# Expert biases as three bf16 pieces times ones, in a mixture-of-experts kernel on one core

## The chip, the cores and the metric

The program runs on one core of a Trainium2 chip. The metric is device time in microseconds (us); lower is better. A core has TensorE (PE in the profile; PEld is its weight-load side), VectorE (DVE), ScalarE (ACT), GpSimd (POOL) and SyncE (SP), whose queue issues DMAs; ACT and POOL issue DMAs as well. The profile comes from one profiled execution.

## The reference

`x` has 32 sequences of 256 tokens of 128 numbers (8192 tokens). A linear recurrence with a residual and a layer norm comes first, then a mixture of experts with a residual and a layer norm:

```python
x = layernorm(x + recurrence(x, a_params, B_w, C_w, D))
probs = softmax(x @ router_w + router_b)             # 8 experts
topk_probs, topk_idx = top_k(probs, 2)
weights = zeros.at[token, topk_idx].add(topk_probs)  # 8 weights a token, two of them not zero
shared = gelu(x @ sw1 + sb1) @ sw2 + sb2             # 128 -> 256 -> 128
h1 = gelu(einsum('td,edh->teh', x, rw1) + rb1)
expert = einsum('teh,ehd->ted', h1, rw2) + rb2       # rb2 has 8 x 128 numbers
x = layernorm(x + shared + einsum('ted,te->td', expert, weights))
```

All of it is f32. The change concerns where `sb2` (128 numbers) and `rb2` (8 x 128) are added.

## The kernel before, in words

Tokens are worked on in 64 tiles of 128, 16 groups of four tiles, 8 pairs of groups. The instruction order of each engine is written out by hand, with semaphores between them.

The **first half** is a pipeline over groups. Step `i` turns the recurrence into products and scans for group `i` (`to_state` on PE, `rotated` on DVE, `from_state` on PE), takes the mean and variance of group `i-1` (`moments` on DVE, `inverse_root` on POOL, `normalise` on ACT), transposes the rows of group `i-2` (`turned_rows`), computes router logits of group `i-3` (`logits`), and for a pair of groups chooses two experts (`choose`), their weights (`weigh`), and the place of each token in a list ordered by pair of experts (`ranks`, `slotted`). `ranks` is the kernel's one use of bf16 products: one of 252 columns (line 559) and eight of 224, 196 and so on down to 28 (line 561), 1260 in all; `logits` (line 550) has f32 products of 8 columns. From step 6 on (`LAG`), group `i-6` gets the shared expert, in two units of two tiles: `shared_first(v)`, a GELU on ACT (`shared_hidden`), and `shared_second(v)`, whose result DVE adds to the row (`summed`). POOL then scatters the rows of the group to DRAM by their place (`scatter`, one indirect DMA a tile). After the last step the remaining shared units follow one another on PE, among the last router work and the building of a block table on DVE and PE.

In the kernel before, `shared_second` also adds the biases. `weigh` writes the 9 weights of each token (8 experts and a one) into `w9`; once a pair of groups `turned_weights` transposes them on PE, `weight_columns` copies them to `w9T` on ACT, and in each tile a third f32 product (line 604) multiplies the 72 rows of `w9T` by a table `rb9` that is zero except for the 9 bias rows of that tile:

```python
for b in range(HB):
    mm(o, hsb[v % 2][:, b, t * P:(t + 1) * P], s2[:, b, :], start=b == 0, stop=False)
last = mm(o, w9T[j % 2][:, :], rb9[:, v % 4 * 2 + t, :], start=False, stop=True)
```

`rb9` is cleared by POOL and filled by sixteen small loads on SP's queue, behind the expert weights and ahead of the fifth input group. SP also copies weights into a DRAM table of pairs of experts.

The **second half** runs 78 turns (`MB`) of 128 rows on PE: 37 blocks (`FULL`) that hold one pair of experts each, 14 turns of extras, and 27 blocks (`REST`) of left rows. A turn has two experts; each has a first layer (line 743), a GELU on ACT (line 1009) and a second layer (line 767), two f32 products of 128 columns in each layer. One f32 product is two passes in the profile, so a turn is sixteen passes; the blocks' rows are first transposed on PE (lines 725 and 728). DVE multiplies each second layer by the token's weight and adds it to the row (lines 1468 and 1474), takes mean and variance, POOL the root (line 862), DVE normalises (line 1499), POOL writes the row by an indirect DMA (line 866). The left rows are gathered by POOL (line 871), the first one for turn 10, after all scatters have landed. A turn's experts come from a table by registers (`bass.ds(experts[k], 1)`), except in the extras, where they are constants.

Of the kernel before, what the change touches and what calls it, by code (L numbers as in the profile page):

```python
# [8 lines left out]
BF16 = mybir.dt.bfloat16  # L9
# [111 lines left out]
CHOICE_TURN = 2  # L121
BASES, MAPS, SMALL, BIG = 2, 2, 6,  2 + 2 * E + 2 * PT

# [55 lines left out]
def build(nc, consts, tables, u, a_params, B_w, C_w, D, router_w, router_b, sw1, sb1, sw2, sb2, rw1, rb1, rw2, rb2, out):  # L179
# [6 lines left out]
    with ExitStack() as ctx:  # L186
# [21 lines left out]
        def routing(name, rows=P):  # L208
# [27 lines left out]
        b1r = sb("b1r", [(E + 1) * HB, P])  # L236
        rb9 = sb("rb9", [PT * M9, PT, P])

# [23 lines left out]
        wt = sb("wt", [P, 2, PT, E])  # L262
        w9 = sb("w9", [P, PT, M9])
        w9T = [sb(f"w9T{i}", [PT * M9, P]) for i in range(2)]
        rc = sb("rc", [P, 6, PT])
# [45 lines left out]
            sem(n) for n in ("stats", "aggr", "mv_sb", "pow_sb", "rstd_sb", "x1_sb", "x1T_ps", "x1T_sb", "pre_sb"))  # L311
        lg_ps, lg_sb, lgs_sb, ex_sb, route, bins_sb, w9_sb, w9T_ps, w9T_sb, meta_sb = (
            sem(n) for n in ("lg_ps", "lg_sb", "lgs_sb", "ex_sb", "route", "bins_sb", "w9_sb", "w9T_ps", "w9T_sb", "meta_sb"))
        rank_ps, rank_sb, hrank_sb, slots_sb, slot_sb = (
# [41 lines left out]
        def sums_of(g, t):  # L356

            return r_bank(g)[:, t * P:(t + 1) * P] if g < FRONT else pay[:, g * TPG + t, X_AT:X_AT + P]

        LATE = (NG - LAG + 1) // 2  # L360

        def w9T_bank(j):

            return (ps_b2 if j >= LATE else ps_x1T)[0:PT * M9, 0:P]

# [39 lines left out]
        def _(sp):  # L405
# [18 lines left out]
            for dst, src in small:  # L424
                sp.dma_start(dst, src).then_inc(small_in, 16)
            load(2)
            load(3)
            big = [(s1[:, :], sw1), (s2[:, :, :], sw2.rearrange("(b h) d -> h b d", b=HB))]
            for e in range(E):
                big.append((wall[:, e, 0:HID], rw1[e]))  # L430
                big.append((w2all[:, e, :, :], rw2[e].rearrange("(b h) d -> h b d", b=HB)))
            assert len(big) + 2 * PT == BIG
            for dst, src in big:
                sp.dma_start(dst, src).then_inc(w_in, 16)
            sp.wait_ge(set_pool, 1)
            for t in range(PT):
                sp.dma_start(rb9[t * M9:t * M9 + E, t, :], rb2).then_inc(w_in, 16)
                sp.dma_start(rb9[t * M9 + E:(t + 1) * M9, t, :], sb2.rearrange("(o d) -> o d", o=1)).then_inc(w_in, 16)
            sp.wait_ge(w_in, BIG * 16)
# [37 lines left out]
        def _(pe):  # L477
# [50 lines left out]
            def turned_rows(g):  # L528
                pe.wait_ge(x1_sb, g + 1)
                if g == 0:  # L530
                    pe.wait_ge(set_act, 4)
                reused(pe, x1T_sb, g)
                reused(pe, w9T_sb, min((g + 2 - LAG) // 2 + 1, LATE))
                for t in range(TPG):
                    last = pe.transpose(ps_x1T[:, t * P:(t + 1) * P], pay[:, g * TPG + t, X_AT:X_AT + P], ident)  # L535
                last.then_inc(x1T_ps, 1)
# [27 lines left out]

            def turned_weights(j):
                pe.wait_ge(w9_sb, j + 1)
                if j >= LATE:
                    pe.wait_ge(z_sb, NG)
                    pe.wait_ge(w9T_sb, j)
                else:  # L570
                    pe.wait_ge(x1T_sb, 2 * j + LAG - 2)
                pe.transpose(w9T_bank(j), w9[:, :, :].rearrange("p t e -> p (t e)"), ident).then_inc(w9T_ps, 1)

            def shared_first(v):
# [15 lines left out]
            def shared_second(v):  # L590
                g, j = v // 2, v // 4
                pe.wait_ge(sh_sb, v + 1)
                pe.wait_ge(w9T_sb, j + 1)
                if v == 0:
                    pe.wait_ge(x1_sb, 5)
                if g == NG - 4:
                    pe.wait_ge(pre_sb, NG - FRONT)
                elif v % 2 == 0:
                    reused(pe, xs_sb, g - 1 if g > NG - 4 else g)
                for t in range(2):  # L600
                    o = sy_bank(v)[:, (v % 2 * 2 + t) * P:(v % 2 * 2 + t + 1) * P]
                    for b in range(HB):
                        mm(o, hsb[v % 2][:, b, t * P:(t + 1) * P], s2[:, b, :], start=b == 0, stop=False)  # L603
                    last = mm(o, w9T[j % 2][:, :], rb9[:, v % 4 * 2 + t, :], start=False, stop=True)  # L604
                last.then_inc(sy_ps, 1)
# [24 lines left out]
            for i in range(-1, NG - 1):  # L630
                s = group(i, LAG)
                if group(i, 0) is not None:
                    to_state(i)
                if i == 0:
                    output_maps()
                if s is not None:
                    shared_first(2 * s)
                inputs(i + 1)
                if i == LAG:
                    ranks(0)  # L640
                if group(i, 1) is not None:
                    from_state(i - 1)
                if s is not None:
                    if s % 2 == 0:
                        turned_weights(s // 2)
                    shared_first(2 * s + 1)
                    shared_second(2 * s)
                if group(i, 3) is not None:
                    logits(i - 3)
                if i % 2 and i > 5:  # L650
                    ranks((i - 5) // 2)
                if s is not None:
                    shared_second(2 * s + 1)
                if group(i, 2) is not None:
                    turned_rows(i - 2)
# [11 lines left out]
            from_state(NG - 1)  # L667
            turned_weights(NP - 3)
            turned_rows(NG - 3)
# [17 lines left out]
            shared_first(2 * s + 7)  # L687
            turned_weights(NP - 2)
            logits(NG - 2)
# [12 lines left out]
            shared_first(2 * s + 11)  # L702
            turned_weights(NP - 1)
            shared_first(2 * s + 12)
# [41 lines left out]
            def second_layer(m, experts):  # L746
# [9 lines left out]
                if CHOICE_TURN <= m < CHOICE_TURN + 2:  # L756
                    pe.wait_ge(choice_sb, 1)
                    mm(more[:, 0:REST * E], onesf[:, :], choice[:, m - CHOICE_TURN, :, :].rearrange("p j e -> p (j e)"),
                       start=True, stop=True)
                for k in range(2):  # L760
                    pe.wait_ge(h_sb, 2 * m + k + 1)
                    for b in range(HB):
                        if extras(m):
                            w = w2all[:, experts[k], b, :]
                        else:
                            w = w2all[:, bass.ds(experts[k], 1), b, :].rearrange("p o d -> p (o d)")
                        last = mm(ps_y[v][:, k * P:(k + 1) * P], hid[v][:, k, b, :], w, start=b == 0, stop=b == HB - 1)  # L767
                last.then_inc(y_ps, 1)
# [30 lines left out]
        def _(pool):  # L799
            pool.memset(rb9[:, :, :], 0.0).then_inc(set_pool, 1)  # L800
            pool.memset(half[:, :], -0.5)
            pool.memset(x1T[:, T:], 0.0)
# [8 lines left out]
            pool.memset(lgx[:, :, E + 1], 0.0)  # L811
            pool.memset(w9[:, :, E], 1.0)
            pool.memset(pay[:, 0:NT, G_AT + E:ROW], 0.0).then_inc(set_pool, 1)
# [6 lines left out]
            pool.tensor_copy(carry[:, 0, :], routing("start"))  # L820
            pool.tensor_copy(before[:, :], routing("before")).then_inc(set_pool, 1)

            def skipped(g):
# [15 lines left out]
            def scatter(g):  # L839
# [3 lines left out]
                for t in range(g * TPG, (g + 1) * TPG):  # L843
                    pool.indirect_dma_start(rows_d, bass.IndirectOffsetOnAxis(ap=sidx[:, t:t + 1], axis=0),  # L844
                                            row(t).bitcast(I32), None).then_inc(scattered if g < 2 * FIRST else scattered_last, 16)

            for i in STEPS:
                if group(i, LAG + 1) is not None and i < NG - 1:
# [41 lines left out]
        def _(act):  # L890
# [40 lines left out]

            def weight_columns(j):
                act.wait_ge(w9T_ps, j + 1)
                reused(act, sy_ps, 4 * (j - 1))
                act.copy(w9T[j % 2][:, :], w9T_bank(j)).then_inc(w9T_sb, 1)

            def exponents(j):
# [4 lines left out]
            for i in range(-1, NG - 1):  # L942
# [8 lines left out]
                if s is not None:  # L951
                    if s % 2 == 0:
                        weight_columns(s // 2)
                    shared_hidden(2 * s + 1)
# [9 lines left out]
            shared_hidden(2 * s + 2)  # L964
            weight_columns(NP - 3)
            normalise(NG - 2)
# [11 lines left out]

            weight_columns(NP - 2)
            shared_hidden(2 * s + 7)  # L980
# [5 lines left out]

            weight_columns(NP - 1)
            shared_hidden(2 * s + 11)
# [31 lines left out]
        def _(dve):  # L1020
# [160 lines left out]
            def weigh(j):  # L1181
# [10 lines left out]
                dve.wait_ge(route, k)  # L1192
                reused(dve, w9T_ps, j)
                TT(wt[:, 0, :, :], hot[:, 0, :, :], over_e(w12[:, :, 1]), ALU.mult)
# [6 lines left out]
                dve.wait_ge(route, k)  # L1201
                TT(w9[:, :, 0:E], wt[:, 0, :, :], wt[:, 1, :, :], ALU.add).then_inc(w9_sb, 1)
                yield
                TT(pay[:, tiles, G_AT:G_AT + E], wt[:, 0, :, :], wt[:, 1, :, :], ALU.add)
# [346 lines left out]
```

## Time and profile before

| what | value |
|---|---|
| median of 3 runs | 347.97 us (345.96 to 348.68) |
| profiled execution | 345.73 us, of which its span is 343.9 us |
| PE busy | 326.3 us, 95% of the span |
| PE weight loads busy | 300.0 us, 87% |
| DVE, ACT, POOL busy | 256.6, 194.2, 213.5 us |
| mean granted clock of PE | 0.988 |

Busy time is a sum over stages with different limits. Matmuls overlap in the pipe, so a pass's own duration (about 275 ns) is longer than the distance from one to the next; distances are read from the starts or from the chain of waits, which counts each instruction until the next one on it begins. A bracket such as `[0.81 <-PE bank L508]` is the idle time of the engine ahead of that instruction and what ended it.

### The profile page before, as it was taken

The numbers are of one execution on the slowest core, as the hardware profiler recorded it, in microseconds if no ns is written. First come the engines' busy times: TensorE is split into PE (matmuls) and PEld (weight loads), VectorE is DVE, ScalarE is ACT, GpSimd is POOL, SyncE is SP. The second block draws the span as 40 slices with busy tenths as digits, with TensorE's granted clock in tenths as the row PEclk, the third lists the DMA queues.
The fourth block names the chain that finished last, engine by engine and source line by source line (L and its number), as shares of the span: only waits on it lengthen the run. The fifth ranks groups of instructions, "written<-read, shape, count | busy, mean of one in ns | idle before, by whom it ended". The sixth has DMA issues, their size and how long they took to land.

```text
span 343.9 us, 9087 instructions
## 1 busy us (share of the span) xinstructions
PE 326.3 (95%) x2566; PEld 300.0 (87%) x2566; DVE 256.6 (75%) x994; ACT 194.2 (56%) x548; POOL 213.5 (62%) x242
## 2 busy tenths in 40 slices
PE   4999979999999999999999999999999999999990
PEld 3568868988888898899998899999999999999990
DVE  4998994998989899887767666656666644666782
ACT  2224444557455475748364567777775666666650
POOL 3112123577676757257776467777887776577786
PEclk9999998999999999999999999999999999999997
DMA  6939994122221111002378989999864114576311
GB/s 160 288 112 311 304 310 130 66 86 92 79 74 59 65 65 62 8 35 95 115 237 248 313 261 321 309 284 308 265 178 125 54 48 118 172 192 187 109 41 38
DMA packets 42146, 54.38 MB, mean 158 GB/s; under 512 B 5434, under 2 KB 29844, under 8 KB 42100
## 3 DMA queue, kind: packets, MB, share of 16 engines
q1 hardware_dynamic: 35316, 36.80, 37.6%
q0 software_dynamic: 6416, 16.88, 13.8%
q8 instruction: 24, 0.39, 0.5%
q14 instruction: 22, 0.18, 0.2%
q10 hardware_dynamic: 368, 0.13, 0.1%
HBM read 33.28 MB, written 20.50 MB: 156 GB/s over the span
## 4 chain that ended last, share of the span: by engine, by line
PE 75%; DVE 8%; POOL 7%; issue 4%; DMA 4%; ACT 2%; ACTq 0%; POOLq 0%; DVEq 0%
PE bank L767 16%; PE bank L743 16%; PE bank L603 8%; PE bank L586 8%; PE bank L604 4%; PE bank L507 3%; PE bank L550 3%; PE bank L508 3%; POOL out_dram L866 3%; PE bank L523 3%; PE bank L522 3%; POOL slot_rows L844 2%; PE bank L535 2%; DMA slot_rows<-pay,sidx 1%; PE bank L498 1%
## 5 line engine op out<-in xcount | busy, mean ns | idle before, releaser
L1009 ACT ACTIVATE hid<-bank,wb 128x128 f32<-128x128 f32 x256 | 73.0, 368 | 24.1 <-PE bank L743 20.6
L767 PE MATMUL bank<-w2all,hid 128*128 (+1 forms) x624 | 83.0, 276 | 0.1
L844 POOL DMA_INDIRECT slot_rows<-pay,sidx x64 | 66.8, 1044 | 23.2 <-issue 17.5
L767 PEld LDWEIGHTS bank<-w2all,hid 128*128 128x128 f32 x624 | 75.9, 192 | 1.2 <-issue 1.0
L866 POOL DMA_INDIRECT out_dram<-pay x64 | 63.5, 992 | 18.4 <-issue 15.2
L743 PE MATMUL bank<-x1T,wb 128*128 128x128 f32 x512 | 67.8, 276 | 0.0
L743 PEld LDWEIGHTS bank<-x1T,wb 128*128 128x128 f32 x512 | 62.2, 192 | 0.2 <-issue 0.2
L835 POOL TENSOR_TENSOR rstd<-ve,half 128x4 f32<-128x4 f32 x16 | 17.5, 1093 | 57.8 <-DVE nm L1112 57.8
L603 PE MATMUL bank<-s,hsb 128*128 128x128 f32 x256 | 41.0, 283 | 0.0
L603 PEld LDWEIGHTS bank<-s,hsb 128*128 128x128 f32 x256 | 35.9, 196 | 1.4 <-issue 0.3
L1468 DVE SCALAR_TENSOR_TENSOR pay<-bank,pay 128x128 f32<-128x128 f32 (+1 forms) x51 | 17.8, 348 | 24.5 <-PE bank L767 24.1
L586 PE MATMUL bank<-x1T,s 128*128 128x256 f32 x128 | 34.0, 389 | 1.8 <-ACT hsb L929 1.8
L929 ACT ACTIVATE hsb<-bank,sb1c 128x256 f32<-128x256 f32 x64 | 26.7, 468 | 15.7 <-PE bank L586 12.5
L871 POOL DMA_INDIRECT pay<-slot_rows,gidx x27 | 26.3, 973 | 12.4 <-issue 7.4
L920 ACT ACTIVATE pay<-pay,nbias,rstd 128x128 f32<-128x128 f32 x40 | 16.5, 482 | 30.0 <-POOL nbias L837 30.0
L586 PEld LDWEIGHTS bank<-x1T,s 128*128 128x128 f32 x128 | 22.8, 192 | 8.7 <-issue 4.8
L1499 DVE TENSOR_SCALAR pay<-pay,mvb,rstdb 128x128 f32<-128x128 f32 x64 | 23.2, 363 | 7.3 <-POOL rstdb L862 7.3
L604 PE MATMUL bank<-rb,w9T 72*128 72x128 f32 x128 | 25.1, 277 | 0.0
L522 PE MATMUL bank<-m1T,hc 128*128 128x128 f32 x128 | 24.8, 276 | 0.0
L523 PE MATMUL bank<-m2T,hs 128*128 128x128 f32 x128 | 24.8, 275 | 0.0
L862 POOL TENSOR_TENSOR rstdb<-veb,half 128x2 f32<-128x2 f32 (+2 forms) x24 | 19.8, 825 | 7.4 <-DVE veb L1493 6.9
L1474 DVE SCALAR_TENSOR_TENSOR pay<-bank,pay 128x128 f32<-128x128 f32 (+1 forms) x51 | 16.9, 332 | 7.6 <-DVE pay L1468 6.3
(201 smaller groups left out, 618.7 us busy)
## 6 DMA issues: line engine op xcount, KB each, us to landing
wb<-pair_weights SPq DMA_DIRECT2D x64, 258.0 KB, 3.9
pay<-slot_rows SPq DMA_DIRECT2D x37, 136.0 KB, 3.9
xg<-in_L_attn_u_dram SPq DMA_DIRECT2D x16, 256.0 KB, 3.9
pair_weights<-wall SPq DMA_DIRECT2D x2, 903.0 KB, 8.0
pair_weights<-wall SPq DMA_DIRECT2D x2, 774.0 KB, 11.1
pair_weights<-wall SPq DMA_DIRECT2D x2, 645.0 KB, 9.9
pair_weights<-wall SPq DMA_DIRECT2D x2, 516.0 KB, 8.8
wall<-in_L_ffn_rw_dram SPq DMA_DIRECT2D x8, 128.0 KB
```

Of the source, the lines that this page charges most:

```text
L522: mm(ps_r[:, c], hc[g % 2][:, c], m1T[:, :], start=True, stop=False)
L523: last = mm(ps_r[:, c], hs[g % 2][:, c], m2T[:, :], start=False, stop=g >= FRONT)
L586: last = mm(ps_sh[:, b * 2 * P:(b + 1) * 2 * P], s1[:, b * P:(b + 1) * P], x1T[:, v * 2 * P:(v + 1) * 2 * P], start=True, stop=True)
L603: mm(o, hsb[v % 2][:, b, t * P:(t + 1) * P], s2[:, b, :], start=b == 0, stop=False)
L604: last = mm(o, w9T[j % 2][:, :], rb9[:, v % 4 * 2 + t, :], start=False, stop=True)
L743: last = mm(ps_h[v][k][:, b * P:(b + 1) * P], w[:, b * P:(b + 1) * P], columns[k], start=True, stop=True)
L767: last = mm(ps_y[v][:, k * P:(k + 1) * P], hid[v][:, k, b, :], w, start=b == 0, stop=b == HB - 1)
L844: pool.indirect_dma_start(rows_d, bass.IndirectOffsetOnAxis(ap=sidx[:, t:t + 1], axis=0), row(t).bitcast(I32), None).then_inc(scattered if ...
L866: pool.indirect_dma_start(out_d, bass.IndirectOffsetOnAxis(ap=row(n)[:, I_AT:I_AT + 1].bitcast(U32), axis=0), summand(n), None).then_inc(y ...
L871: pool.indirect_dma_start(row(FULL + j).bitcast(I32), None, rows_d, bass.IndirectOffsetOnAxis(ap=gidx[:, j:j + 1], axis=0)).then_inc(tail_ ...
L929: last = act.activation(hsb[v % 2][:, b, :], ps_sh[:, b * 2 * P:(b + 1) * 2 * P], ACT.Gelu, bias=sb1c[:, b:b + 1])
L1009: last = act.activation(hid[v][:, k, b, :], ps_h[v][k][:, b * P:(b + 1) * P], ACT.Gelu, bias=w[:, HID + b:HID + b + 1])
```

## The change

The biases no longer go through weights. Each bias row is split into three bf16 pieces whose sum is the f32 number (`brow`, `bpart`, `bias3`, a table of 3 partitions x 9 rows x 128). A bias enters an output as one bf16 product of 3 rows: a block of ones (3 x 128) times the 3 pieces. `sb2` opens each of the 64 tiles' sums in `shared_second`; `rb2` of the expert opens each of the two sums of a second layer in every turn, before the wait for the hidden columns, so that the token's weight multiplies it together with the layer. POOL makes the pieces once at the start (`bias_pieces`: seven operations on 27 partitions and a DMA), from six small loads that SP issues between input groups 2 and 3. `w9`, `w9T`, `rb9`, their sixteen loads, eight transposes, eight copies on ACT, eight adds on DVE and 64 f32 products go.

```diff
-BASES, MAPS, SMALL, BIG = 2, 2, 6,  2 + 2 * E + 2 * PT
+BASES, MAPS, SMALL, BIG, PIECES = 2, 2, 6, 2 + 2 * E, 3
...
@@ SP
             load(2)
+            for k in range(PIECES):
+                sp.dma_start(brow[k * M9:k * M9 + E, :], rb2).then_inc(brow_in, 16)
+                sp.dma_start(brow[k * M9 + E:(k + 1) * M9, :], sb2.rearrange("(o d) -> o d", o=1)).then_inc(brow_in, 16)
             load(3)
...
-            sp.wait_ge(set_pool, 1)
-            for t in range(PT):
-                sp.dma_start(rb9[t * M9:t * M9 + E, t, :], rb2).then_inc(w_in, 16)
-                sp.dma_start(rb9[t * M9 + E:(t + 1) * M9, t, :], sb2.rearrange("(o d) -> o d", o=1)).then_inc(w_in, 16)
             sp.wait_ge(w_in, BIG * 16)
...
@@ PE, turned_rows
-                reused(pe, w9T_sb, min((g + 2 - LAG) // 2 + 1, LATE))
...
-            def turned_weights(j):
-                pe.wait_ge(w9_sb, j + 1)
...
-                pe.transpose(w9T_bank(j), w9[:, :, :].rearrange("p t e -> p (t e)"), ident).then_inc(w9T_ps, 1)
...
@@ PE, shared_second
                 pe.wait_ge(sh_sb, v + 1)
-                pe.wait_ge(w9T_sb, j + 1)
                 if v == 0:
                     pe.wait_ge(x1_sb, 5)
+                    pe.wait_ge(bias_in, 16)
...
+                    mm(o, allones[0:PIECES, :], bias3[:, E, :], start=True, stop=False)
                     for b in range(HB):
-                        mm(o, hsb[v % 2][:, b, t * P:(t + 1) * P], s2[:, b, :], start=b == 0, stop=False)
-                    last = mm(o, w9T[j % 2][:, :], rb9[:, v % 4 * 2 + t, :], start=False, stop=True)
+                        last = mm(o, hsb[v % 2][:, b, t * P:(t + 1) * P], s2[:, b, :], start=False, stop=b == HB - 1)
...
@@ PE, second_layer
                 for k in range(2):
+                    y = ps_y[v][:, k * P:(k + 1) * P]
+                    if extras(m):
+                        mm(y, allones[0:PIECES, :], bias3[:, experts[k], :], start=True, stop=False)
+                    else:
+                        mm(y, allones[0:PIECES, :], bias3[:, bass.ds(experts[k], 1), :].rearrange("p o d -> p (o d)"),
+                           start=True, stop=False)
                     pe.wait_ge(h_sb, 2 * m + k + 1)
...
-                        last = mm(ps_y[v][:, k * P:(k + 1) * P], hid[v][:, k, b, :], w, start=b == 0, stop=b == HB - 1)
+                        last = mm(y, hid[v][:, k, b, :], w, start=False, stop=b == HB - 1)
...
@@ POOL
-            pool.memset(rb9[:, :, :], 0.0).then_inc(set_pool, 1)
...
+            def bias_pieces():
+                n = PIECES * M9
+                pool.wait_ge(brow_in, 2 * PIECES * 16)
+                pool.tensor_copy(bpart[:, 0, :], brow[:, :]).then_inc(bpart_sb, 1)
+                at = brow[:, :]
+                for k in range(1, PIECES):
+                    behind = routing("before", n)[:, n - k * M9:n - k * M9 + 1].to_broadcast([n, P])
+                    pool.wait_ge(bpart_sb, 3 * k - 2)
+                    pool.tensor_tensor(bsum[:, k - 1, :], bpart[:, k - 1, :], behind, ALU.mult).then_inc(bpart_sb, 1)
+                    pool.wait_ge(bpart_sb, 3 * k - 1)
+                    pool.tensor_tensor(bsum[:, k - 1, :], at, bsum[:, k - 1, :], ALU.subtract).then_inc(bpart_sb, 1)
+                    pool.wait_ge(bpart_sb, 3 * k)
+                    pool.tensor_copy(bpart[:, k, :], bsum[:, k - 1, :]).then_inc(bpart_sb, 1)
+                    at = bsum[:, k - 1, :]
+                pool.wait_ge(bpart_sb, 3 * PIECES - 2)
+                pool.dma_start(bias3[:, :, :], bpart[:, PIECES - 1, :]).then_inc(bias_in, 16)
...
+            bias_pieces()
             for i in STEPS:
...
@@ ACT
-            def weight_columns(j):
...
-                act.copy(w9T[j % 2][:, :], w9T_bank(j)).then_inc(w9T_sb, 1)
...
@@ DVE, weigh
-                reused(dve, w9T_ps, j)
...
-                TT(w9[:, :, 0:E], wt[:, 0, :, :], wt[:, 1, :, :], ALU.add).then_inc(w9_sb, 1)
-                yield
```

## Rows read from the trace of the kernel before

**Rows 1.** Busy time by stage: PE, PEld, DVE, ACT, POOL, then clock, DMA

```profile
80.44:100.48 20.04, 20.04 (x148) 17.61 (x147) 18.74 (x67) 11.42 (x25) 13.86 (x15) 1.00 0.25 84
...
203.83:258.29 54.46, 54.35 (x485) 54.16 (x486) 34.29 (x146) 40.76 (x135) 43.81 (x45) 1.00 0.90 279
258.29:334.75 76.46, 76.44 (x682) 76.06 (x680) 49.48 (x195) 47.96 (x169) 55.77 (x61) 1.00 0.41 116
```

**Rows 2.** DVE in order of time: start, duration, line, operation, shapes

```profile
80.48 0.69 DVE L1073 TENSOR_TENSOR scan<-bank,power 128x512 f32<-128x512 f32 x1 [0.81 <-PE bank L508]
...
88.42 0.22 DVE L1202 TENSOR_TENSOR w<-wt 128x64 f32<-128x64 f32 x1
...
89.97 1.47 DVE L1219 TENSOR_TENSOR hrank<-chosen,rank 128x224 f32<-128x224 bf16 x1
...
153.64 0.39 DVE L1219 TENSOR_TENSOR hrank<-chosen,rank 128x224 f32<-128x224 bf16 x1
```

**Rows 3.** What DVE waited for, 60 to 141 us: total, times, longest

```profile
DVE scan L1073 <- PE bank L508: 4.6, 5, 1.3
```

**Rows 4.** POOL in order of time, from the last scatters to the first gather

```profile
150.58 1.06 POOL L844 DMA_INDIRECT slot_rows<-pay,sidx  x1 [0.55 <-issue]
...
184.10 0.95 POOL L844 DMA_INDIRECT slot_rows<-pay,sidx  x1 [1.72 <-DVE pay L1231]
...
193.58 0.96 POOL L844 DMA_INDIRECT slot_rows<-pay,sidx  x1 [0.30 <-issue]
199.55 0.99 POOL L871 DMA_INDIRECT pay<-slot_rows,gidx  x1 [5.02 <-DMA slot_rows<-pay,sidx]
```

**Rows 5.** PE in order of time: first shared products, turn 10, the last ones

```profile
51.90 1.73 PE L586 MATMUL bank<-x1T,s 128*128 128x256 f32 x4 [1.79 <-ACT hsb L929]
...
203.83 0.33 PE L728 MATMUL bank<-cst,pay 128*128 128x128 f32 x1 [0.24 <-DMA pay<-slot_rows,gidx]
...
332.71 2.03 PE L767 MATMUL bank<-w2all,hid 128*128 x16
```

**Rows 6.** The last instruction of POOL in order of time

```profile
341.22 0.97 POOL L866 DMA_INDIRECT out_dram<-pay  x1 [0.30 <-issue]
```

**Rows 7.** Chain of waits in a step without `ranks`: start, duration until the next

```profile
73.74 0.11 PE bank L572
...
75.83 0.22 PE bank L604 x2
76.06 0.79 PE bank L550 x8
76.85 0.55 PE bank L603 x4
...
77.62 0.45 PE bank L603 x4
```

**Rows 8.** The same chain in a step with `ranks`, lines 559 and 561

```profile
66.49 0.12 PE bank L559
66.61 0.45 PE bank L561 x8
67.06 0.54 PE bank L603 x4
```

**Rows 9.** Register instructions ahead of line 767: duration ns min/median/max, first and last start

```profile
L767 PEldq FUSED_REGOPS x256: 46/46/56, 187.0 to 334.0; - x128
L767 PEldq ALU_OP x192: 32/36/47, 186.8 to 333.7; - x192
```

**Rows 10.** PE's busy time, granted clock and DMA in 2 us behind PE's wait

```profile
52.00:54.00 2.00, 2.00 (x7) 0.57 0.63 206
```

**Rows 11.** POOL in order of time at the start

```profile
11.71 0.45 POOL L819 TENSOR_TENSOR skipd<-cst,skip 128x128 f32<-128x128 f32 x1
...
20.75 1.05 POOL L835 TENSOR_TENSOR rstd<-ve,half 128x4 f32<-128x4 f32 x1 [8.20 <-DVE nm L1112]
```

**Rows 12.** SP's queue in order of time: the first two loads of the bias table

```profile
17.03 0.37 SPq L437 DMA_DIRECT2D rb<-in_L_ffn_rb_dram  x1
17.44 0.26 SPq L438 DMA_DIRECT2D rb<-in_L_ffn_sb_dram  x1
```

More of the change, by code:

```diff
@@ L236, in build @@
         b1r = sb("b1r", [(E + 1) * HB, P])
-        rb9 = sb("rb9", [PT * M9, PT, P])
+        brow = sb("brow", [PIECES * M9, P])
+        bsum = sb("bsum", [PIECES * M9, 2, P])
+        bpart = sb("bpart", [PIECES * M9, 3, P], BF16)
+        bias3 = sb("bias3", [PIECES, M9, P], BF16)
         xg = [sb(f"xg{i}", [P, TPG, P]) for i in range(4)]
@@ L262, in build @@
         wt = sb("wt", [P, 2, PT, E])
-        w9 = sb("w9", [P, PT, M9])
-        w9T = [sb(f"w9T{i}", [PT * M9, P]) for i in range(2)]
         rc = sb("rc", [P, 6, PT])
@@ L311, in build @@
             sem(n) for n in ("stats", "aggr", "mv_sb", "pow_sb", "rstd_sb", "x1_sb", "x1T_ps", "x1T_sb", "pre_sb"))
-        lg_ps, lg_sb, lgs_sb, ex_sb, route, bins_sb, w9_sb, w9T_ps, w9T_sb, meta_sb = (
-            sem(n) for n in ("lg_ps", "lg_sb", "lgs_sb", "ex_sb", "route", "bins_sb", "w9_sb", "w9T_ps", "w9T_sb", "meta_sb"))
+        lg_ps, lg_sb, lgs_sb, ex_sb, route, bins_sb, meta_sb = (
+            sem(n) for n in ("lg_ps", "lg_sb", "lgs_sb", "ex_sb", "route", "bins_sb", "meta_sb"))
+        brow_in, bpart_sb, bias_in = (sem(n) for n in ("brow_in", "bpart_sb", "bias_in"))
         rank_ps, rank_sb, hrank_sb, slots_sb, slot_sb = (
@@ L358, in sums_of @@
             return r_bank(g)[:, t * P:(t + 1) * P] if g < FRONT else pay[:, g * TPG + t, X_AT:X_AT + P]
-        LATE = (NG - LAG + 1) // 2
-        def w9T_bank(j):
-            return (ps_b2 if j >= LATE else ps_x1T)[0:PT * M9, 0:P]
         def r_reader(g):
@@ L431, in _ @@
                 big.append((w2all[:, e, :, :], rw2[e].rearrange("(b h) d -> h b d", b=HB)))
-            assert len(big) + 2 * PT == BIG
+            assert len(big) == BIG
             for dst, src in big:
                 sp.dma_start(dst, src).then_inc(w_in, 16)
-            sp.wait_ge(set_pool, 1)
-            for t in range(PT):
-                sp.dma_start(rb9[t * M9:t * M9 + E, t, :], rb2).then_inc(w_in, 16)
-                sp.dma_start(rb9[t * M9 + E:(t + 1) * M9, t, :], sb2.rearrange("(o d) -> o d", o=1)).then_inc(w_in, 16)
             sp.wait_ge(w_in, BIG * 16)
@@ L563, in ranks @@
                 last.then_inc(rank_ps, 1)
-            def turned_weights(j):
-                pe.wait_ge(w9_sb, j + 1)
[L567 to L571, printed above, removed]
-                pe.transpose(w9T_bank(j), w9[:, :, :].rearrange("p t e -> p (t e)"), ident).then_inc(w9T_ps, 1)
             def shared_first(v):
@@ L590, in shared_second @@
             def shared_second(v):
-                g, j = v // 2, v // 4
+                g = v // 2
                 pe.wait_ge(sh_sb, v + 1)
-                pe.wait_ge(w9T_sb, j + 1)
                 if v == 0:
                     pe.wait_ge(x1_sb, 5)
+                    pe.wait_ge(bias_in, 16)
                 if g == NG - 4:
@@ L643, in _ @@
                 if s is not None:
-                    if s % 2 == 0:
-                        turned_weights(s // 2)
                     shared_first(2 * s + 1)
@@ L667, in _ @@
             from_state(NG - 1)
-            turned_weights(NP - 3)
             turned_rows(NG - 3)
@@ L687, in _ @@
             shared_first(2 * s + 7)
-            turned_weights(NP - 2)
             logits(NG - 2)
@@ L702, in _ @@
             shared_first(2 * s + 11)
-            turned_weights(NP - 1)
             shared_first(2 * s + 12)
@@ L799, in _ @@
         def _(pool):
-            pool.memset(rb9[:, :, :], 0.0).then_inc(set_pool, 1)
-            pool.memset(half[:, :], -0.5)
+            pool.memset(half[:, :], -0.5).then_inc(set_pool, 1)
             pool.memset(x1T[:, T:], 0.0)
@@ L811, in _ @@
             pool.memset(lgx[:, :, E + 1], 0.0)
-            pool.memset(w9[:, :, E], 1.0)
             pool.memset(pay[:, 0:NT, G_AT + E:ROW], 0.0).then_inc(set_pool, 1)
@@ L930, in shared_hidden @@
                 last.then_inc(sh_sb, 1)
-            def weight_columns(j):
-                act.wait_ge(w9T_ps, j + 1)
-                reused(act, sy_ps, 4 * (j - 1))
-                act.copy(w9T[j % 2][:, :], w9T_bank(j)).then_inc(w9T_sb, 1)
             def exponents(j):
@@ L951, in _ @@
                 if s is not None:
-                    if s % 2 == 0:
-                        weight_columns(s // 2)
                     shared_hidden(2 * s + 1)
@@ L964, in _ @@
             shared_hidden(2 * s + 2)
-            weight_columns(NP - 3)
             normalise(NG - 2)
@@ L977, in _ @@
             shared_hidden(2 * s + 6)
-            weight_columns(NP - 2)
             shared_hidden(2 * s + 7)
@@ L985, in _ @@
             shared_hidden(2 * s + 10)
-            weight_columns(NP - 1)
             shared_hidden(2 * s + 11)
```

## Prediction

> **What bounds the kernel now.** I read the busy time of the engines by stage first, then the chain of waits inside a stage, then what each engine waited for, then the hand-over between the two halves. The stage table [rows 1] shows TensorE (PE) busy for all of the steady first half (one pair of steps, 20.04 us) and of the second half (203.83 to 334.75), at a granted clock of 1.00, the 2.4 GHz level. In the last stage 682 passes took 76.44 us: 0.112 a pass, 1.79 a turn of sixteen (2.02 with two transposes). What is worth reading is what stands right behind it. In the first half VectorE (DVE) is busy 18.74 of 20.04, and its only wait in a pair is 0.81 us for PE's state products [rows 2]; over 60 to 141 us it waited five times, 4.6 us in all [rows 3]. So a faster PE brings at most that here, then DVE sets the pace. The two halves join through GpSimd (POOL): after the last scatter at 193.58 it waits for the landing and issues the first gather at 199.55 [rows 4], and PE waits for that gathered row at 203.83, in turn 10 [rows 5]. What PE wins in the first half counts only as far as this gather comes earlier. From there PE runs without a gap to its last product [rows 5], and POOL's writes end the span at 342.2 [rows 6]. The profiled execution took 345.73 us (span 343.9, 1.8 around it), against a median of 347.97 of the runs; I add the change in us to the median.
>
> **What is removed from PE.** Each of the 64 tiles loses one f32 product of weights and biases, two passes, 0.22 us; each of the 8 pairs of groups loses one transpose, 0.11 us [rows 7].
>
> **What a bias product costs.** This is the term that decides: 64 are added in the first half, 156 in the second (two in each of 78 turns), each bf16, 3 rows, 128 columns. The trace holds no bf16 product of 128 columns between f32 ones, so I bound it. By columns alone: nine bf16 products with 1260 columns together took 0.12 + 0.45 us [rows 8], so 128 columns take 0.058. But each f32 pass behind it needs its weights loaded. Products of only 8 columns go by in 0.79 us for eight, 0.099 each [rows 7]: that is the load, not the columns. And the group of four f32 passes behind a short product takes 0.55 instead of 0.45 behind 8 columns [rows 7], and 0.54 behind the 28-column bf16 product [rows 8]. So the f32 load begins only when the short product begins, and takes about 0.10. A bias product of 0.058 then hides half of the load that follows it: it costs the load, 0.105 (0.095 exposed plus some 0.012 of the 28 columns). Its own load lies beside an f32 pass of 0.11 and is hidden. I take 0.105, because the rows for it have the same order of instructions (bf16, then f32); ends 0.058 and 0.19, the upper one with the register work of a dynamic address (46 and 36 ns a piece [rows 9]) not hidden.
>
> Against that stands a rule. The Trainium skill's page TensorE: Matmul & The Clock Gate, section Back-to-back issue gap, gives about 81 ns per product for sustained pairs of load and product at 128 columns, and 56 ns for an isolated gap. The rows here show 0.10 for the f32 load alone. By 81 ns the sum below would be 3.4 us smaller. The page's section LDWEIGHTS says that a load's time goes by columns and not by rows, so three rows would save nothing; that speaks against this change, and no run here has shown it for three rows.
>
> **First half.** PE saves 0.22 - 0.105 = 0.115 a tile, so 8 x 0.115 + 0.11 = 1.03 a pair; in all 64 x 0.115 + 8 x 0.11 = 8.2 us. DVE loses one add a pair, 0.22 with its tail, some 0.15 of its queue (estimate) [rows 2]. Its pair can shrink by 0.81 + 0.15 = 0.96, just less than PE's 1.03. Four pairs and the wait at 140.6 give DVE 4.6 + 5 x 0.15 = 5.3, less some 0.8 since PE wins too little in the first shared step to fill the 1.3 us wait there: **4.5 us**. Ends 2 and 6.5: DVE's multiplication of chosen and ranks takes 1.47 where POOL's multiplication starts just before it and 0.39 without [rows 2]. Drop the add ahead of it and it may get in first, 1.1 a pair; PE's 1.03 a pair then caps at about 5. If orders shift the other way it loses as much.
>
> **The join.** POOL's scatters run nearly back to back from 150.58, one each 1.27 us, with one gap: 1.72 before 184.10, for DVE's sums behind the last shared products [rows 4]. PE comes to these 8 us earlier, so the gap shrinks to the usual 0.3: 1.4 us. The gather is then 4.5 + 1.4 = **5.9 us earlier**. PE would be at turn 10 by 8.2 less eight second layers x 0.21 = 6.5 us earlier, so it waits there longer by 0.6 to 1.2 us: the rest of PE's first-half gain is lost. Such a wait may cost clock: before 51.90 PE had waited 1.79 us [rows 5], and the granted clock of the next 2 us was 0.57 [rows 10], mostly the 1.2 GHz level. I put 0.3 us for it (0 to 2).
>
> **Second half.** PE has no gap to hide anything, so 70 second layers x 2 x 0.105 = **+14.7 us**. The wait for the hidden columns stands behind the first bias product, but PE did not wait there. At the end POOL is behind: it closes 7.4 us after PE's last product [rows 5, 6]. With PE's pair of turns at 4.0 instead of 3.58, POOL's two writes at 1.27 [rows 6] and a root of 0.7 (estimate; the wider ones took 1.05 [rows 11]) no longer pile up: **-1.1** (0 to -2.2).
>
> **Start.** POOL gets seven operations on 27 partitions and one DMA issue between about 12 and its first root at 20.75, where it had waited 8.2 us for DVE [rows 11]. At 0.45 each like the 128x128 product, that is 3.2 us and hidden; if that cover were gone, they and some 1.2 us of issue would stand ahead of every root. What may show is DVE being held while POOL reads: the 1.47 against 0.39 is such a case. Bounds 0 to 2; I take **0.5**. The skill's page SBUF — State Buffer, section Who interferes with whom, says that a VectorE instruction with two SBUF inputs and a GpSimd one that reads SBUF exclude each other for the whole instruction, which agrees with 1.47. By it all seven could hold DVE, 3 us at worst. SP issues six small loads ahead of the fourth input group, at 0.25 to 0.4 us each [rows 12] some 2 us; that group is needed two steps after the first. Sixteen loads fewer (about 5 us of issue) let the later input and pair loads go sooner. The bias DMA on POOL's queue has until the first shared products, at 51.90 [rows 5]. The cleared table (POOL), eight copies on ScalarE and eight adds on DVE go. I count nothing for all these, since PE, without a gap, or DVE sets the pace where they stood; if the cover of the six issues failed, they would cost 2 us.
>
> **Sum** against 345.73: -4.5 - 1.4 + 14.7 - 1.1 + 0.3 + 0.5 = **+8.5 us**, so 354.2; by the median 347.97 + 8.5 = **356.5**.
>
> **Rivals.** (1) The bias product is cheap, the side that is not slower: the next f32 weights are loaded beside the pass before, and only columns count, 0.058. Then 140 x 0.058 = 8.1, the join still brings 5.9 (PE's greater gain is lost in turn 10), the end 0.9: -5.9 + 8.1 - 0.9 + 0.8 = +2.1, and with DVE's multiplication let through about -0.2: 348 to 350. It decides below about 0.043 to 0.058 a product, where 140 of them equal what join and end bring. For it: the load engine does run beside products. Against it: 0.54 and 0.55 against 0.45. Chance 0.20. The skill's isolated gap of 56 ns would be this case. (2) The sequencer can't keep up with the added register addresses: 112 dynamic bias products x 0.08 = +9, so 365. For it: a turn already has seven such register instructions [rows 9]; against: PE had no gap in 130 us [rows 1]. Chance 0.11. (3) Faster, under 344.5: the first half gives its upper 6.5 + 1.4, the bias stays under its columns at 0.04, and the end gives 2.2: -7.9 + 5.6 - 2.2 = -4.5, so 343.5. It needs three steps to fail in one direction: 0.05. The forecast's own case has 0.64, with 352 to 360 as its range.
>
> **How the numbers follow.** A measurement of this kernel tells about 1% (3.5 us). Forecast and (2) are slower; (1) is nearly all within 1%; a little of (3) is, too. I give faster 0.07, same 0.19, slower 0.74. The range reaches from the cheap case to the forecast's upper bounds: 347.5 to 362; it leaves out most of (2) and (3).
>
> **What would show it.** In the changed profile: bias products in the second half set the distance from the last f32 pass before them to the next one, 0.10 to 0.11 more than without, a turn of 2.00 instead of 1.79 where no rows are transposed, 2.23 instead of 2.02 where they are; DVE without waits between 60 and 140 us and a pair near 19.1; the gather some 6 us earlier and a PE wait of 1 to 2 us in turn 10; POOL closing 6 us after PE. Wrong would be a turn only 0.12 longer (rival 1), one over 0.3 longer (rival 2), or a first half that doesn't shorten, which would put the time above 360.

## Result and profile after

The changed kernel took 405.41 us (median of 4, 402.25 to 410.05) against 346.97 (345.27 to 348.68) for the kernel before: ratio 1.168, 95% interval 1.160 to 1.176. The profiled execution took 402.25 us, its span 400.5 against 343.9, so 56.6 us more; its granted clock is 0.995. The forecast was +8.5 and its range ended at 362. Medians and ranges here are over all runs and the ratios over the fast ones, so the two need not divide out exactly.

The chain of waits of the changed kernel in the second half (start, duration until the next piece):

```profile
330.76 0.89 PE bank L723 x8
331.65 0.16 PE bank L745
331.81 0.64 PE bank L753 x4
332.45 0.16 PE bank L745
332.61 0.64 PE bank L753 x4
333.25 0.89 PE bank L723 x8
```

A turn goes from 330.76 to 333.25: 2.49 us, where it was 1.79 [rows 1]. L723 is the first layer, eight f32 passes, unchanged at 0.89. L745 is a bias product: 0.16 us instead of the 0.058 of its columns. L753 is the second layer's four f32 passes behind it: 0.64 instead of 0.445 [rows 7]. So one bias product costs 0.16 + 0.195 = 0.35 (0.355 unrounded), 0.70 a turn. PE stays busy all the while, and the granted clock is full:

```profile
258.29:391.00 132.71, 132.71 (x964) 113.07 (x965) 61.66 (x246) 63.01 (x218) 70.49 (x75) 1.00 0.33 97
```

This is the stage table; PEld, the weight loads, falls to 113.07 of 132.71 where it was 76.06 of 76.46 [rows 1]. PE counts as busy, but in 19.6 us of this stretch no weights are loading. The timelines of PEld and PE show where those gaps lie (start, duration, line, shapes):

```profile
330.49 0.97 PEld L723 LDWEIGHTS bank<-x1T,wb 128*128 128x128 f32 x8
331.58 0.09 PEld L745 LDWEIGHTS bank<-bias,allones 3*128 3x128 bf16 x1
331.74 0.52 PEld L753 LDWEIGHTS bank<-w2all,hid 128*128 128x128 f32 x4
```

```profile
330.59 1.06 PE L723 MATMUL bank<-x1T,wb 128*128 128x128 f32 x8
331.58 0.22 PE L745 MATMUL bank<-bias,allones 3*128 x1
331.74 0.71 PE L753 MATMUL bank<-w2all,hid 128*128 x4
```

The loads of L723 end at 331.46. The bias's load (0.09) starts only at 331.58, together with the bias product itself, and the f32 load behind it only at 331.74, together with its own first pass. On neither side does a load start ahead of its product; in the run with 128 rows below, both do.

The first half and the join, by GpSimd's timeline (the first line is the split bias going out, the second the first root):

```profile
15.71 0.88 POOL L823 DMA_DIRECT2D bias<-bpart  x1 [0.32 <-POOL bpart L820]
20.66 1.04 POOL L837 TENSOR_TENSOR rstd<-ve,half 128x4 f32<-128x4 f32 x1 [4.08 <-DVE nm L1105]
...
187.90 0.95 POOL L846 DMA_INDIRECT slot_rows<-pay,sidx  x1 [3.48 <-DVE pay L1221]
...
197.43 0.96 POOL L846 DMA_INDIRECT slot_rows<-pay,sidx  x1 [0.30 <-issue]
203.44 0.99 POOL L874 DMA_INDIRECT pay<-slot_rows,gidx  x1 [5.05 <-DMA slot_rows<-pay,sidx]
```

The start cost nothing: the first root comes at 20.66, before at 20.75 [rows 11]. The gap ahead of the last scatters grew from 1.72 to 3.48, and the first gather comes 3.9 us later instead of 5.9 earlier [rows 4]. Turn 10, recognised by its first transposed rows (L708), starts without a wait at 212.69, 8.9 later than before [rows 5]; PE sets it there, not the gather. From there to the end of PE's last product it is 179.4 us instead of 130.9, 48.5 more; 70 turns x 0.70 = 49. POOL closes 6.6 us after PE, before 7.45 [rows 5, 6]:

```profile
391.43 0.71 PE L753 MATMUL bank<-w2all,hid 128*128 x4
```

```profile
397.73 0.97 POOL L869 DMA_INDIRECT out_dram<-pay  x1 [0.30 <-issue]
```

8.9 + 48.5 - 0.9 = 56.5, all but 0.1 of the difference.

### The profile page after: what moved, and what is told of

Read it like the earlier page. It is cut to its first block, busy times and chain, and to the rows that moved or that the text cites. A ratio compares the mean times of both kernels' runs of the same rounds, so it can differ in the third digit from the quotient of the medians.

```text
span 400.5 us, 9253 instructions
## 1 busy us (share of the span) xinstructions
PE 383.5 (96%) x2650; PEld 316.4 (79%) x2650; DVE 256.5 (64%) x986; ACT 193.7 (48%) x540; POOL 217.6 (54%) x248
## 4 chain that ended last, share of the span: by engine, by line
PE 85%; DVE 9%; POOL 2%; issue 1%; ACT 1%; DMA 1%; POOLq 0%
PE bank L753 25%; PE bank L723 17%; PE bank L589 10%; PE bank L571 7%; PE bank L745 5%; PE bank L544 3%; PE bank L587 3%; PE bank L518 2%; PE bank L517 2%; PE bank L502 2%; PE bank L503 2%; PE bank L529 1%; DVE scan L1073 1%; PE bank L743 1%; PE bank L705 1%
## 5 line engine op out<-in xcount | busy, mean ns | idle before, releaser
L753 PE MATMUL bank<-w2all,hid 128*128 (+1 forms) x624 | 111.0, 301 | 0.0
L753 PEld LDWEIGHTS bank<-w2all,hid 128*128 128x128 f32 x624 | 81.3, 190 | 10.7 <-issue 0.5
L846 POOL DMA_INDIRECT slot_rows<-pay,sidx x64 | 68.1, 1064 | 24.0 <-issue 18.0
L723 PE MATMUL bank<-x1T,wb 128*128 128x128 f32 x512 | 67.8, 275 | 0.0
L723 PEld LDWEIGHTS bank<-x1T,wb 128*128 128x128 f32 x512 | 62.2, 192 | 0.2 <-issue 0.2
L1458 DVE SCALAR_TENSOR_TENSOR pay<-bank,pay 128x128 f32<-128x128 f32 (+1 forms) x51 | 17.8, 350 | 55.4 <-PE bank L753 55.3
L589 PE MATMUL bank<-s,hsb 128*128 128x128 f32 x256 | 45.5, 300 | 0.0
L589 PEld LDWEIGHTS bank<-s,hsb 128*128 128x128 f32 x256 | 33.4, 190 | 4.3
L745 PE MATMUL bank<-bias,allones 3*128 x128 | 28.8, 225 | 0.0
L1458 DVE SCALAR_TENSOR_TENSOR pay<-bank,gates,pay 128x128 f32<-128x128 f32 x27 | 9.5, 351 | 30.1 <-PE bank L753 30.1
L1002 ACT ACTIVATE hid<-bank,wall 128x128 f32<-128x128 f32 x56 | 16.0, 367 | 18.9 <-PE bank L723 18.9
```

The source lines that it names most:

```text
L589: last = mm(o, hsb[v % 2][:, b, t * P:(t + 1) * P], s2[:, b, :], start=False, stop=b == HB - 1)
L723: last = mm(ps_h[v][k][:, b * P:(b + 1) * P], w[:, b * P:(b + 1) * P], columns[k], start=True, stop=True)
L745: mm(y, allones[0:PIECES, :], bias3[:, bass.ds(experts[k], 1), :].rearrange("p o d -> p (o d)"), start=True, stop=False)
L753: last = mm(y, hid[v][:, k, b, :], w, start=False, stop=b == HB - 1)
L1002: last = act.activation(hid[v][:, k, b, :], ps_h[v][k][:, b * P:(b + 1) * P], ACT.Gelu, bias=w[:, HID + b:HID + b + 1])
L1458: dve.scalar_tensor_tensor(out=sum_a, in0=ps_y[v][:, 0:P], scalar=gate_a, in1=sum_a, op0=ALU.mult, op1=ALU.add).then_inc(z1_sb, 1)
```

## Experiments

Theory A: the stall belongs to the number of rows. A product whose weights stand on few rows would use the array in another division than one on 128 rows, and each change of division would let the array run empty before the next weights are loaded, on both sides. Theory B: the change of kind, bf16 between f32, does it. Theory C: it belongs to the product that opens an accumulation. The prediction's own rival, the sequencer, is a fourth.

**128 rows.** The table of pieces is cleared on 128 partitions and both kinds of product read all of them; the result is the same sum.

```diff
-        bias3 = sb("bias3", [PIECES, M9, P], BF16)
+        bias3 = sb("bias3", [128, M9, P], BF16)
...
-    mm(y, allones[0:PIECES, :], bias3[...], start=True, stop=False)
+    mm(y, allones[0:128, :], bias3[...], start=True, stop=False)
...
+            pool.memset(bias3[:, :, :], 0.0)
```

> The changed kernel with each bias product made 128 rows tall (the 3 pieces, then 125 rows of zeros; the ones block is 128 x 128). Same count, kind (bf16) and columns. Theory A, row class: the array works in another row division for a 3-row product than for the 128-row passes around it, and empties on both sides; with 128 rows that is gone and only the f32 load behind the short product shows: 0.10 to 0.11 a product, a turn of 2.00 us, total 352 to 357. Theory B, change of kind: a bf16 product that opens a sum of f32 passes stalls them; rows don't matter: 0.35 a product, a turn of 2.50, total 400 to 408. Theory C, opening product: passes that add to columns just opened by a short product wait for it; as B in time, 400 to 408.

Measured: 355.06 (353.44 to 358.28, 4 runs) against 344.85 (343.19 to 348.76, 7 runs), ratio 1.034, interval 1.027 to 1.040. But for POOL's clearing, the instructions, kinds and dynamic addresses are the same, and it takes 50 us less than the changed kernel. The chain of waits:

```profile
301.69 0.89 PE bank L723 x8
302.59 0.06 PE bank L745
302.64 0.50 PE bank L753 x4
```

The next bias product starts at 303.14 and the next turn at 303.70, after 2.01 us. A product takes 0.055 and delays the f32 group by 0.055: 0.11. This is the price that the prediction took for three rows. B, C and the sequencer would have left the stall where it was. The weight loads and the products, in order of time:

```profile
302.31 0.10 PEld L745 LDWEIGHTS bank<-bias,allones 128*128 128x128 bf16 x1
302.42 0.22 PE L745 MATMUL bank<-bias,allones 128*128 x1
```

Here the bias's load starts 0.11 ahead of its product, beside the f32 pass before. With three rows it started with the product. The load itself is no shorter to speak of: 0.09 for three rows, 0.10 for 128. The gather and DVE's waits over 60 to 141 us:

```profile
192.36 0.99 POOL L875 DMA_INDIRECT pay<-slot_rows,gidx  x1 [4.58 <-DMA slot_rows<-pay,sidx]
```

```profile
DVE scan L1067 <- PE bank L503: 0.6, 3, 0.2
```

The gather is 7.2 earlier than in the profile of before, and DVE's waits fell from 4.6 to 0.6 [rows 3]. Some 1.7 us of the 7.2 is not the change's: the profile of before ran 4 us at a clock of 0.57 (last section), this one did not (an estimate, which takes lost PE time to move the gather one for one).

**65 and 64 rows.** The same with 65 and with 64 in place of 128, to find where the price jumps.

> As the run with 128 rows, but 65 rows (3 pieces and 62 rows of zeros). Theory A with classes of 32, 64 and 128 rows: the same as 128 rows, a turn of 2.00, 352 to 357. Theory A with a price by the number of rows: between the two, some 375. Theories B and C: 400 to 408.

> 64 rows (3 pieces and 61 rows of zeros), one row fewer than the run beside it. Theory A with classes of 32, 64 and 128 rows: the stall is back, a turn of 2.50, 400 to 408. Theory A with a price by the number of rows: some 375. Theories B and C: 400 to 408, so this run tells only together with the one of 65 rows.

Measured: 357.40 and 408.52, one run each. The chains of waits, first with 65 rows, then with 64:

```profile
301.57 0.89 PE bank L723 x8
302.46 0.06 PE bank L745
302.52 0.50 PE bank L753 x4
```

```profile
342.02 0.89 PE bank L723 x8
342.92 0.16 PE bank L745
343.07 0.64 PE bank L753 x4
```

One row more takes the whole stall away, and 64 rows cost what three cost. So it is not the amount of data, but a step between 64 and 65. In time the 64-row profile is 6.2 above that of the changed kernel with the same chain; 4.9 of it is there by the gather (208.37 against 203.44), behind a granted clock of 0.50 from 54 to 64 us, the 1.2 GHz level.

**One f32 row.** Both kinds of bias as a single f32 row of two passes, no split: the kind is that of its neighbours, the row count small.

```diff
-    mm(y, allones[0:PIECES, :], bias3[...], start=True, stop=False)
+    mm(y, onesf[0:1, :], biasf[...], start=True, stop=False)
```

> The bias as one f32 product of one row (a one times the f32 bias row, loaded as it is; no pieces, no work on GpSimd), two passes of 128 columns. Theory A: the stall of the row class stays, with one pass more: 0.16 + 0.11 + 0.20 = some 0.47 a product, a turn of 2.73, total 418 to 425. Theory B: no change of kind, two plain passes of 0.11: 0.22 a product, a turn of 2.23, total some 366. Theory C: two passes are not short, 0.22 to 0.25, total 366 to 372.

Measured: 465.47, one run; theory A had expected 418 to 425.

```profile
402.80 0.89 PE bank L722 x8
403.69 0.41 PE bank L744 x2
404.11 0.64 PE bank L752 x4
```

With no change of kind the stall stands: 0.64 behind it, as with three rows. B falls from this side too. But the product takes 0.41 for two passes, and the whole is 0.61 against 0.47 expected. In PE's timeline one such product starts at 300.82, its second pass at 301.03 and the f32 group behind it at 301.23: 0.21 and 0.20 a pass, each some 0.10 more than the 0.11 of a pass among 128-row ones [rows 7]. So the second f32 pass on one row pays again, where a second bf16 product on three rows does not (last run below); why was not tried.

**No bias at all.** Both kinds of bias product left out (the output lacks the second layers' biases), which leaves the gain alone.

```diff
-    mm(y, allones[0:PIECES, :], bias3[...], start=True, stop=False)
...
-    last = mm(y, hid[v][:, k, b, :], w, start=False, stop=b == HB - 1)
+    last = mm(y, hid[v][:, k, b, :], w, start=b == 0, stop=b == HB - 1)
```

> Both kinds of bias product are left out (the output lacks the biases of the second layers); the small loads, the split into pieces and all else of the change stay. What is left is the gain alone: PE's first half without the weighted products, with DVE setting the pace, and the join. The prediction's steps give a gather 5.9 us earlier, the run with 128 rows showed 7.2; the second half has a turn of 1.79, 70 turns from turn 10 on as before, POOL closing some 7.4 us after PE. So 6 to 8 us under the kernel before, 338 to 341 on a chip where that takes 346. If the gain of the first half were itself limited by PE (no DVE bound), it would be 64 x 0.22 + 0.9 = 15 us less, near 332. If the rest of the change (POOL's seven operations, the loads) cost something that the 128 row run hid, the time would be 342 or more.

Measured: 340.88 (338.28 to 345.41, 10 runs) against 345.38 (342.69 to 349.61, 13 runs), ratio 0.985, interval 0.981 to 0.990. The chain of waits, the gather, and DVE's waits over 40 to 141 us:

```profile
260.73 0.89 PE bank L722 x8
261.62 0.89 PE bank L747 x8
```

```profile
194.32 0.99 POOL L868 DMA_INDIRECT pay<-slot_rows,gidx  x1 [4.74 <-DMA slot_rows<-pay,sidx]
```

```profile
DVE lg L1122 <- PE bank L544: 2.1, 1, 2.1
DVE scan L1060 <- PE bank L503: 1.3, 1, 1.3
```

The turn is 1.78, the gather 5.2 earlier, and the span (338.7) is shorter by the same 5.2. The removal takes 64 x 0.22 + 0.9 = 15 us from PE and gives 4 to 5. DVE sets the pace, as the prediction had it: it is busy 39.0 of the 40 us from 60 to 100, over 60 to 141 it waits for PE once, 1.3 us, and the gain of 15 on PE moves the gather no further than the 8 of the run with 128 rows (5.2 against 5.5 without the clock).

**Only the experts' products left out.** The shared ones of three rows stay (the output lacks the experts' biases).

> Only the 156 experts' products of the second half are left out (the output lacks the experts' biases); the 64 shared products of three rows stay in the first half. Theory A (a change of the array's row class costs on both sides, 0.354 a product): the turn falls back to 1.79 and the second half is as long as before; the first half stays as in the changed kernel, with 0.354 - 0.22 = 0.13 a tile more than before, the gather near 203.4; so 405 less 78 x 0.708 = 55, 348 to 352. Rival (the products only account for part, and the turn has become longer for another reason, such as the wait for the hidden columns that now stands behind the first bias product): a turn above 1.85, a time above 355.

Measured: 349.75, one run against 345.38.

```profile
260.61 0.89 PE bank L723 x8
261.50 0.89 PE bank L748 x8
```

```profile
202.80 0.99 POOL L869 DMA_INDIRECT pay<-slot_rows,gidx  x1 [4.38 <-DMA slot_rows<-pay,sidx]
```

The turn is back at 1.78, and the 64 shared products alone make the gather 3.25 later than before. From turn 10 to PE's end it is 130.7 us, before 130.9. So the 156 experts' products account for some 52 to 56 us (402.25 and 405.41 less 349.75; 78 turns x 0.70 = 55), and nothing else makes the second half longer.

**Each product twice.** The second half's three-row products issued twice in a row into the same columns (the experts' biases count twice).

```diff
-    mm(y, allones[0:PIECES, :], bias3[...], start=True, stop=False)
+    for again in range(2):
+        mm(y, allones[0:PIECES, :], bias3[...], start=again == 0, stop=False)
```

> Each of the second half's three-row products is issued twice in a row into the same columns (the experts' biases count twice). Theory A: the price is that of the two changes of row class, so the second product, of the class of the first, adds its columns alone, 0.055: 78 x 2 x 0.055 = 8.6 us more than the changed kernel, 414. Rival A2: within the small class a product waits for its own load too (91 ns in the records), 0.1 to 0.16 each: 16 to 25 us more, 421 to 430. Rival D (any product of few rows costs 0.35 by itself, whatever stands ahead of it): 55 us more, 460.

Measured: 411.50, one run; its span, 409.6, is 9.1 above that of the changed kernel.

```profile
337.24 0.89 PE bank L723 x8
338.13 0.21 PE bank L746 x2
338.35 0.64 PE bank L754 x4
```

The second product on three rows adds 0.05, its columns, and its load is hidden. The price is that of going from 128 rows to few and coming back, not one per product, as theory A had it (8.6 us expected, 9.1 measured).

No version with all the biases in it beats the kernel before. The most that the removal gives is 5 us (no bias at all), and 140 products from turn 10 on at the cheap price, 0.11, are 15 us.

## Why the prediction was wrong

**The step that failed** is the price of a bias product: "it costs the load, 0.105", with "its own load lies beside an f32 pass of 0.11 and is hidden". It measured 0.35. The rows for it had the order of instructions right (bf16, then f32), but the bf16 products in them stand on 128 rows (128*128 in PE's timeline, [rows 8]), and I carried their price over to three. Neither half of the step held: the bias's own load was not hidden, and the f32 load behind it did not start beside the bias product. With 65 or 128 rows that price is right to 0.005; the row count, which I had treated as free, decides. 220 products x (0.35 - 0.11) = 53 us, against 50 between the medians of the changed kernel and the one with 128 rows, and 48.8 between their spans.

The evidence was in the trace of before and I did not read it. The kernel had products on 28 rows already, in PE's timeline around one of the choice products:

```profile
190.55 1.06 PE L743 MATMUL bank<-x1T,wb 128*128 128x128 f32 x8
191.54 0.63 PE L758 MATMUL bank<-choice,onesf 28*128 28x216 f32 x2
192.10 1.16 PE L767 MATMUL bank<-w2all,hid 128*128 x8
193.09 0.27 PE L725 MATMUL bank<-cst,pay 128*128 128x128 f32 x1
```

From 191.54 to 192.10 two passes of 216 columns took 0.56; by a pass of 128 columns at 0.11 they should take 0.38. The eight passes ahead took 0.99 (190.55 to 191.54) instead of 0.89, and so did the eight behind. That is 0.38 for two such passes there and back, and the two one-row passes above cost as much over their 0.22. The weighted products that the change removes stand on 72 rows and go by in 0.22 for two passes [rows 7], without a stall. A look at the row counts of the shapes would have set an upper end near 0.4; 140 products from turn 10 on at 0.4 are 56 us, a time above 400 (an estimate).

The Trainium skill's page TensorEngine Tiling (Array Packing), section Key Properties, says that "Changing tiling mode (not just tile) drains the TensorE", and its section Available Configurations lists tilings of 128, 64 and 32 rows. That agrees with the step between 64 and 65 rows and with the stall on both sides (0.16 instead of 0.055, 0.64 instead of 0.50), though no tile was asked for in this kernel. That it is the division of the array that changes is the word of that page of the Trainium skill; what the runs show is the step and the price on both sides.

**The upper end.** It was 0.19, with "the register work of a dynamic address" not hidden, and rival 2, which was to show as a turn over 0.3 longer; no rival had a dearer product. The turn is 0.70 longer, but not by the sequencer: the shared products have a fixed address and the same stall, as the chain of the changed kernel's first half shows, and with 65 rows the same dynamic addresses cost nothing.

```profile
83.80 0.16 PE bank L587
83.96 0.64 PE bank L589 x4
```

**First half, 4.5 us, and join, 5.9.** In the changed kernel the sign turned: a tile costs 0.16 + 0.64 = 0.80 where it cost 0.45 + 0.22, so PE loses 0.13 x 64 less the eight transposes' 0.9, 7.5 us, and the gather comes 3.9 later. At the price that the steps assumed (128 rows) they held in kind: DVE's waits went, the gap of 1.72 before the last scatters closed, and the gather came 7.2 earlier, 5.5 without the clock. Their sizes were off both ways: the run of scatters starts at 145.76 instead of 150.58, 4.8 earlier and some 3.1 without the clock, where 4.5 was forecast; and 2.4 more come up to the gather, where 1.4 was. That the total is near 5.9 is partly luck. The wait in turn 10 (0.6 to 1.2) did not come there, nor the 0.3 put down for its clock: PE started turn 10 at 197.43 with no wait. Without any bias it waited 0.89.

**End, -1.1.** -0.9 in the changed kernel. With 128 rows 7.0 us lie between PE's end and POOL's, so -0.5: over-estimated for the turn of 2.0 it was meant for.

**Start, +0.5.** -0.1: seven operations on POOL ran in its wait. Two DVE operations beside them took longer, the one at 14.31 0.94 instead of 0.69 and the one at 10.38 0.54 instead of 0.34, but the first root came no later. The zeros (SP's loads, the bias DMA, the removed adds) held.

**The whole sum at the assumed price.** +8.5 predicted; the kernel with 128 rows measured +10.2 by medians (9.4 to 13.9 by the interval). Its profile is 7.8 above that of before: turn 10 starts 6.4 earlier, from there to PE's end it takes 14.6 longer (14.7 forecast), and the end gives 0.5. With the 1.7 of the clock it would be some 9.5; the rest up to 10.2 was not traced.

## What to carry to other kernels

Before adding a small product to a stream of full ones, look at the row count of its weights and at what stands on both sides of it. In this kernel a bf16 product of 128 columns on 3 or 64 rows between 128-row ones cost 0.35 us, and 0.11 when padded with zero rows to 65 or 128; two such products in a row share the price. A price read from a row holds only for the shape in that row, so compare rows, columns and kind before carrying it over. And a gain on an engine that is not alone at its limit is worth its slack to the next engine (4 to 5 us here, not 15), while a cost in a stretch without a gap counts in full.

## What the runs showed that was not expected

Besides the step between 64 and 65 rows and the dear f32 passes on one row (0.2 us each): the clock behind the wait ahead of the first shared products differs between runs with nearly the same wait. Stage table, 52 to 54 and 54 to 56 us, the granted clock in the third column from the end; first without any bias, then with 128 rows:

```profile
52.00:54.00 2.00, 1.92 (x7) 1.69 (x8) 1.90 (x10) 0.81 (x3) 0.00 (x0) 0.66 0.36 122
54.00:56.00 2.00, 2.00 (x12) 2.00 (x10) 0.44 (x6) 0.66 (x3) 1.36 (x3) 0.50 0.00 0
```

```profile
52.00:54.00 2.00, 1.80 (x12) 1.60 (x13) 1.86 (x9) 1.25 (x4) 0.00 (x0) 1.00 0.46 160
54.00:56.00 2.00, 2.00 (x21) 1.99 (x21) 1.22 (x9) 0.21 (x2) 1.25 (x3) 1.00 0.00 0
```

Behind the same wait of 2.31 us the clock fell to the 1.2 GHz level (0.50) in the first and stayed full in the second; with 65 rows, again behind 2.31 us, it was 0.93 and 0.50, and stayed at 0.50 to 60 us. In before it fell to 0.57 behind a wait of 1.79 [rows 5, 10], in the changed kernel it stayed at 1.00 behind 2.30. So the wait alone does not decide it, and what does stays open. It matters for reading: 4 us at 0.57 are some 1.7 us of PE's work, and the kernel with 65 rows, alike in its chain, lost some 3.4 us of PE's work by 62 us in the same way and has its gather 4.0 us later (196.38) than the one with 128 rows. A difference of a few us between two single profiles is not yet one between two kernels.
